# Four-layer transformer on one core: closing layers joined with the projection behind them

**Profile.** The page is one execution under the profiler, slowest core; times in us unless marked ns, Lnnn a source line. Parts: engine busy times, 40 slices in busy tenths (PEclk is TensorE's granted clock), DMA queues, the critical chain, the costliest instruction groups (busy, mean ns, idle before and its releaser), DMA issues. The chain is left out here.

```text
span 4088.3 us, 84716 instructions
## 1 busy us (share of the span) xinstructions
PE 3628.5 (89%) x32526; PEld 2735.4 (67%) x32526; DVE 2350.7 (57%) x5487; ACT 1946.6 (48%) x3116; POOL 983.4 (24%) x1701
## 2 busy tenths in 40 slices
PE   5789998998979998898897999889899799888998
PEld 3468666776657766676665786567676577656776
DVE  6554586655436458665543645856544355585656
ACT  5952356344664336534566432653456642364421
POOL 4502132313210213221321021422232001242212
PEclk7999999998989999999998999999999899999999
DMA  5620000101212000100221200010021120001012
GB/s 186 238 83 32 6 2 4 52 1 55 82 40 85 24 1 2 53 3 1 71 68 48 93 6 1 2 55 1 1 94 50 42 93 6 1 2 45 2 58 95
DMA packets 59505, 182.55 MB, mean 45 GB/s; under 512 B 8534, under 2 KB 10328, under 8 KB 54520
## 3 DMA queue, kind: packets, MB, share of 16 engines
q1 hardware_dynamic: 59128, 177.43, 12.1%
HBM read 148.44 MB, written 28.97 MB: 43 GB/s over the span
## 5 line engine op out<-in xcount | busy, mean ns | idle before, releaser
L788 DVE TENSOR_REDUCE a_MX<-a_S 128x1 f32<-128x512 f32 (+2 forms) x864 | 445.5, 552 | 68.1 <-PE a_S L599 55.6
L732 ACT ACTIVATE a_P<-a_S 128x1024 f32<-128x1024 f32 (+1 forms) x360 | 333.1, 939 | 290.4 <-PE a_S L572 289.9
L1332 ACT ACTIVATE next_a_P<-next_bank 128x1024 f32<-128x1024 f32 (+1 forms) x240 | 225.3, 939 | 238.9 <-PE next_bank L1260 197.9
L595 PE MATMUL a_S<-a_KT,a_QT 96*128 96x512 bf16 (+2 forms) x864 | 284.8, 332 | 42.3 <-DVE a_MX L788 39.7
L572 PE MATMUL a_S<-a_QT,a_KT 99*128 99x128 bf16 (+6 forms) x1680 | 283.2, 276 | 3.8 <-ACT a_P L732 2.6
L2728 POOL TENSOR_TENSOR h_hl<-h_g,h_hh 128x512 fp32r<-128x512 f32 (+1 forms) x102 | 131.1, 1286 | 451.9 <-DVE h_hh L133 451.9
L1339 ACT ACTIVATE next_a_P<-next_a_P 128x1024 f32<-128x1024 f32 (+1 forms) x240 | 231.4, 966 | 0.0
L635 PE MATMUL a_O<-a_P,a_Vh 128*32 128x128 f32 (+1 forms) x5184 | 224.6, 276 | 4.4 <-POOL a_P L336 3.0
L336 POOL TENSOR_SCALAR_AFFINE_SELECT a_P<-a_P 128x128 f32<-128x128 f32 (+2 forms) x360 | 126.3, 363 | 365.2 <-ACT a_P L732 342.8
L1284 PE MATMUL next_bank<-next_a_P,next_a_Vh 128*32 128x128 f32 x3456 | 150.8, 290 | 55.6 <-ACT next_a_P L1339 39.4
L635 PEld LDWEIGHTS a_O<-a_P,a_Vh 128*32 128x32 f32 (+1 forms) x5184 | 182.0, 118 | 24.2 <-issue 11.4
(11 more groups left out here) (1155 smaller groups left out, 10389.7 us busy)
## 6 DMA issues: line engine op xcount, KB each, us to landing
h_shares<-gates SPq DMA_DIRECT2D x48, 256.0 KB, 4.4
f3uph<-cut_wup_h SPq DMA_DIRECT2D x12, 768.0 KB, 6.3
f3upl<-cut_wup_l SPq DMA_DIRECT2D x12, 768.0 KB, 7.7
f_w0f<-tern_w0f SPq DMA_DIRECT2D x6, 1024.0 KB, 6.2
f3dnh<-cut_wdn_h SPq DMA_DIRECT2D x15, 384.0 KB, 3.3
f3dnl<-cut_wdn_l SPq DMA_DIRECT2D x15, 384.0 KB, 3.9
X<-in_x SPq DMA_DIRECT2D x8, 512.0 KB, 3.6
out_tokens<-X SPq DMA_DIRECT2D x8, 512.0 KB, 2.6
```

The source lines that it names most:

```text
L595: last = nc.tensor.matmul(dst, QT[0:ROWS, u, 0, qb * P:(qb + 1) * P], KT[0:ROWS, u if kper else 0, 0, a * P:e * P], start=True, stop=(e <= ...
L732: nc.scalar.activation(Pb[(u * NS + s) % NPB][:, 0:w], src[:, 0:w], ACT.Exp, scale=50.0 if cap else scale).then_inc(exp_done, 1)
L788: nc.vector.tensor_reduce(MX[:, qb, (a // 4):(a // 4) + 1], S1[(u * NC + ci) % 2][:, 0:(e - a) * P], AX.X, ALU.max).then_inc(mx_taken, 1)
L1332: nc.scalar.activation(self.Pb[g % self.NPB][:, 0:w], self.Sp[g % 2][:, 0:w], ACT.Tanh, scale=0.25 / 50.0).then_inc(self.tanh_done, 1)
```

**Starting point.**

| | before |
|---|---|
| median of the runs | 4086.45 us |
| the profiled execution | 4090.05 us, span 4088.3 us |
| TensorE, matmul | 3628.5 us, 89% |
| VectorE | 2350.7 us, 57% |
| ScalarE | 1946.6 us, 48% |
| GpSimd | 983.4 us, 24% |
| mean granted TensorE clock | 0.969 |

**Computes.**

```python
x = _layernorm(x + _L2_attn_ref(x, ...))      # retention; its closing is "c4"
x = _layernorm(x + _L2_ffn_ref(x, ...))       # second softmax attention; closing "c5"
x = _layernorm(x + _L3_attn_ref(x, ...))      # third softmax attention; closing "c6"

def _L2_ffn_ref(x, Wa, Wp, w_std, w_rec):     # 16 heads of 16
    fused = x @ Wb                            # 768 columns: q, k, v  ("p2")
    ...                                       # causal softmax attention ("a2")
    return y @ Wp

def _L3_attn_ref(x, q_proj, k_proj, v_proj, o_proj, q_norm, k_norm):
    k = rmsnorm(x @ k_proj.T, k_norm)         # one k, one v, 8 heads of q ("p3")
    q = rmsnorm((x @ q_proj.T).reshape(B, L, H, HD), q_norm)
    v = x @ v_proj.T
    q, k = apply_rope(q), apply_rope(k)       # norm and rotation ("r3")
    ...                                       # causal softmax attention ("a3")
    return ctx @ o_proj.T
```

**Modification.** The blocks p2 and p3 go; a class `Follow` does their work inside the closing, tile by tile: TensorE projects tile t-4 after the product of tile t, ScalarE moves tile t-5 out of PSUM. For the third attention r3 goes as well: sums, root, inverse, rotation and scaling run by pairs of tiles, pairs 0 and 1 on GpSimd, pairs 2 and 3 on VectorE at the end of the block, and only 12 filler matmuls are left. PSUM banks are redistributed: with `follow` the closing's product banks go from 4 to 3 (c4) and from 3 to 2 (c5), its transpose banks to 2. The closing c5 moves to the other side of the boundary of the two groups of blocks, and the attentions write their result to a resident tile Y0.

```diff
-def project_tokens(nc, core, name, XT, W, outs, squares=None, loads=(), fill=None, arrives=None):
-def norm_rope(nc, core, name, QK, SQ, nh, D, cosw, sinw, eps_in, PT):
...
+class Follow:
...
+    def project(self, pe, t, taken):
+        if t == 0 and self.W_loaded:
+            pe.wait_ge(*self.W_loaded)
+        pe.wait_ge(taken, t + 1)
+        for j, (a, e, pieces) in enumerate(self.parts):
+            n = t * len(self.parts) + j
+            if n >= len(self.banks):
+                pe.wait_ge(self.moved, n - len(self.banks) + 1)
...
+            last.then_inc(self.projected, 1)
+
+    def move(self, act, t):
+        nc = self.nc
+        for j, (a, e, pieces) in enumerate(self.parts):
+            n = t * len(self.parts) + j
+            act.wait_ge(self.projected, n + 1)
+            src = self.banks[n % len(self.banks)]
+            if self.norm:
+                nc.scalar.activation(self.SQ[:, t, :], src[:, 0:self.nh * self.D], ACT.Square)
+            for u, v, f in pieces:
+                last = nc.scalar.activation(f(t), src[:, u:v], ACT.Copy)
+            last.then_inc(self.moved, 1)
+
+    def sums(self, dve, links, g):
+        nc, at = self.nc, self.tiles(g)
+        dve.wait_ge(self.moved, 2 * g + 2)
+        links(nc.vector.tensor_reduce(self.R[:, at, :], self.SQ[:, at, :].rearrange("p t (h d) -> p t h d", d=self.D),
+                                      AX.X, ALU.add))
+        nc.vector.tensor_scalar(self.R[:, at, :], self.R[:, at, :], 1.0 / self.D, 1e-6, ALU.mult,
+                                ALU.add).then_inc(self.summed, 1)
...
+    def gpsimd(self, pool):
+        links = Links(pool, self.p_link)
+        for g in range(2):
+            pool.wait_ge(self.moved, 2 * g + 2)
+            self.rotate(self.nc.gpsimd, links, g)
+            self.normalise(pool, self.nc.gpsimd, links, g)
...
 def close_layer(...)
-        NB = 3 if turning else 4
+        NB = (3 if turning else 4) - (1 if follow else 0)
+        NBT = 2 if follow else NB
...
+        if follow:
+            follow.place(c, name, 2 if turning else 3)
...  # TensorE, turn(t)
-                    if t >= NB:
-                        pe.wait_ge(taken, t - NB + 1)
+                    if t >= NBT:
+                        pe.wait_ge(taken, t - NBT + 1)
...  # TensorE, the loop over tiles and its end
                     if out is None and t >= LAG:
                         turn(t - LAG)
-                if out is None:
+                    if follow and t >= LAG + 2:
+                        follow.project(pe, t - LAG - 2, taken)
+                if follow:
+                    for t in range(NT - LAG, NT):
+                        turn(t)
+                        follow.project(pe, t - 2, taken)
+                    for t in range(NT - 2, NT):
+                        follow.project(pe, t, taken)
+                    if follow.norm:
+                        pe.wait_ge(follow.moved, NT)
+                        core.busy(follow.banks[0], 12)
+                elif out is None:
...  # VectorE
                         take(t - LAG - 2)
+                    if follow and follow.norm:
+                        if t == NT - 2:
+                            follow.sums(dve, flinks, 0)
+                        if t == NT - 1:
+                            follow.inverse(dve, 0)
                 scales(NT - 1)
                 if out is None:
                     for t in range(NT - LAG - 2, NT):
+                        if follow and follow.norm and t == NT - 2:
+                            follow.sums(dve, flinks, 1)
                         take(t)
+                if follow and follow.norm:
+                    follow.inverse(dve, 1)
+                    for g in (2, 3):
+                        follow.sums(dve, flinks, g)
+                        follow.rotate(nc.vector, flinks, g)
+                        follow.inverse(dve, g)
+                        follow.normalise(dve, nc.vector, flinks, g)
...  # ScalarE
                     if t:
                         normalise(t - 1)
+                    if follow and t >= LAG + 3:
+                        follow.move(act, t - LAG - 3)
+                        if follow.norm and t == NT - 1:
+                            follow.root(act, 0)
...  # batch and middle
-                    project_tokens(nc, core, "p3", XT, both("w3"), ...
-                    norm_rope(nc, core, "r3", QK, SQ, 9, 32, *ROPE[1], True, 3)
+                    close_layer(nc, core, "c5", X, XT, identf, eps, dense(YT, W["wp"]), light=True,
+                                turning=(Y0, YT, 4), loads=xt_loads, fill=ring, follow=follow)
...
-            close_layer(nc, core, "c4", X, XT, identf, eps, product, light=True)
+            close_layer(nc, core, "c4", X, XT, identf, eps, product, light=True, follow=follow)
...
-            project_tokens(nc, core, "p2", XT, WS["wa"], ...
```

More of the change, by code:

```diff
@@ L1372, in gpsimd, with __init__, place, tiles @@
         yield from blend(self.project.gpsimd(pool), self.norm.gpsimd(pool), self.attention.gpsimd(pool))
+class Follow:
+    def __init__(self, nc, c, core, name, XT, W, parts, W_loaded=None, norm=None):
+        S = lambda n: core.sem(f"{name}_{n}")
+        self.nc, self.XT, self.W, self.parts, self.W_loaded, self.norm = nc, XT, W, parts, W_loaded, norm
+        self.projected, self.moved = S("projected"), S("moved")
+        if norm:
+            self.QK, self.nh, self.D, self.cosw, self.sinw = norm
+            shape = [P, NT, self.nh * self.D]
+            self.SQ = c.enter_context(sbuf(nc, name + "_sq", shape, F32))
+            self.RT = c.enter_context(sbuf(nc, name + "_rot", shape, F32))
+            self.R = c.enter_context(sbuf(nc, name + "_rms", [P, NT, self.nh], F32))
+            self.summed, self.rooted, self.inverted = S("summed"), S("rooted"), S("inverted")
+            self.v_link, self.p_link = S("v"), S("p")
+    def place(self, c, name, n):
+        self.banks = [c.enter_context(psum(self.nc, f"{name}_f{i}", [P, CH], F32)) for i in range(n)]
+    def project(self, pe, t, taken):
[6 more added lines that the diff above has]
+                pe.wait_ge(self.moved, n - len(self.banks) + 1)
+            mms = [m for k in range(KC) for m in pairs([x[:, k, t * P:(t + 1) * P] for x in self.XT],
+                                                       [w[:, k, a:e] for w in self.W])]
+            for i, (x, w) in enumerate(mms):
+                last = self.nc.tensor.matmul(self.banks[n % len(self.banks)][:, 0:e - a], x, w, start=(i == 0),
+                                             stop=(i == len(mms) - 1))
+            last.then_inc(self.projected, 1)
[10 more added lines that the diff above has]
+            last.then_inc(self.moved, 1)
+    def tiles(self, g):
+        return slice(2 * g, 2 * g + 2)
+    def sums(self, dve, links, g):
[5 more added lines that the diff above has]
+                                ALU.add).then_inc(self.summed, 1)
+    def root(self, act, g):
+        act.wait_ge(self.summed, g + 1)
+        at = self.tiles(g)
+        self.nc.scalar.activation(self.R[:, at, :], self.R[:, at, :], ACT.Sqrt).then_inc(self.rooted, 1)
+    def inverse(self, dve, g):
+        dve.wait_ge(self.rooted, g + 1)
+        at = self.tiles(g)
+        self.nc.vector.reciprocal(self.R[:, at, :], self.R[:, at, :]).then_inc(self.inverted, 1)
+    def rotate(self, eng, links, g):
+        at, D, h2, nq = self.tiles(g), self.D, self.D // 2, self.nh - 1
+        q4 = self.QK[:, :, :].rearrange("p t (h d) -> p t h d", d=D)
+        r4 = self.RT[:, :, :].rearrange("p t (h d) -> p t h d", d=D)
+        for s, (u, v) in enumerate(((0, nq), (nq, self.nh))):
+            for half in range(2):
+                to, other = slice(half * h2, (half + 1) * h2), slice((1 - half) * h2, (2 - half) * h2)
+                step = links if (s, half) == (1, 1) else links.later
+                step(eng.tensor_tensor(r4[:, at, u:v, to], q4[:, at, u:v, other],
+                                       self.sinw[:, at, s, to].unsqueeze(2).broadcast_to([P, 2, v - u, h2]), ALU.mult))
+        for s, (u, v) in enumerate(((0, nq), (nq, self.nh))):
+            step = links if s else links.later
+            step(eng.tensor_tensor(q4[:, at, u:v, :], q4[:, at, u:v, :],
+                                   self.cosw[:, at, s, :].unsqueeze(2).broadcast_to([P, 2, v - u, D]), ALU.mult))
+        links(eng.tensor_tensor(self.QK[:, at, :], self.QK[:, at, :], self.RT[:, at, :], ALU.add))
+    def gpsimd(self, pool):
[4 more added lines that the diff above has]
+            self.normalise(pool, self.nc.gpsimd, links, g)
+    def normalise(self, eng, ops, links, g):
+        eng.wait_ge(self.inverted, g + 1)
+        at = self.tiles(g)
+        q4 = self.QK[:, at, :].rearrange("p t (h d) -> p t h d", d=self.D)
+        links(ops.tensor_tensor(q4, q4, self.R[:, at, :].unsqueeze(3).broadcast_to([P, 2, self.nh, self.D]), ALU.mult))
@@ L1375, in close_layer @@
```

(81 more changed lines are left out.)

**Outcome.** Change in run time: +0.40%.

The changed kernel takes 4102.61 us (median of 10 runs, 4099.83 to 4113.82); the kernel before, in 10 runs beside it, 4087.53 us. The ratio is 1.0040, 95% interval 1.0032 to 1.0048: slower by 15 us, 3.8 us for each of the four batch items. The profiled execution took 4101.8 us, its span is 4100.1 us, 11.8 us above the span of before.

What follows compares the result with a forecast made beforehand. TensorE was taken to limit projections, a VectorE and ScalarE latency chain the closings, VectorE with GpSimd r3. Terms summed to about +0.5 to +1 us an item, 2 to 4 us in all, giving 4088 us; range 4072 to 4106.

Steps and rivals of the forecast that it cites:

- third join: Closing c5 with p3 and r3: 3.4 to 3.9 us a tile, 34 us to last projection, norm about 9 us; even.
- GpSimd's rotation beside VectorE: In the third attention's closing, GpSimd rotates while VectorE still does closing work; 1.5 us an item allowed as cost.
- The granted clock is 1.00 in all of them, so no clock is to be won: In the serial blocks c4, p2, c5, p3 and r3, TensorE's granted clock is already 1.00, so nothing to gain there.
- second join: Closing c4 with p2: tiles 4 to 7 cost 4.6 us each; 32.5 to 33 us against 33.8, gain about 0.7 an item.
- strongest way to slower: GpSimd's rotation stretches VectorE's short operations in the closing's tail and pair 2's rotation: 4 us an item, time 4104 us.
- The moved boundary costs the same where it now stands: The boundary of the two groups of blocks, moved with closing c5, was claimed to cost the same in its new place.

**Why the prediction was right or wrong.**

The forecast was 4088 us, a range of 4072 to 4106 us, and chances of 0.42 for no change and 0.33 for slower. The time is 4102.6 us: inside the range, but slower by 0.40% (0.32 to 0.48), where no change was held likeliest.

The main cause of the loss is the third join (closing c5 with projection p3 and norm r3), and in it a clock that was lost. The change replaces 75 filler matmuls by 12, so that TensorE stands idle for 6.4 to 7.7 us before the third attention begins; the granted clock there falls from 1.00 to 0.65 in the first item and 0.52 in the second, so that most of the stretch lies at the lower of its two levels (1.2 of 2.4 GHz). The 18 fillers with which that attention opens then take 5.1 to 6.0 us in place of 3.4, and its first transposes, in order behind them, start later. This cost 9.0 us over the four items, of the 11.8 us by which the profiled spans differ. GpSimd's rotation beside VectorE costs more in itself, about 12 us as measured below, but the forecast had allowed for half of that and the join saves time too: with the moved boundary, the stretch from the second attention to the third rose by 6.2 us in all. With 44 fillers in place of the 12 the clock was 1.00 and the 9.0 us were gone from that stretch; the time of that whole kernel, 1.0024 of before (1.0007 to 1.0041), does not by itself set it apart from the change. The Trainium skill, page "TensorE: Matmul & The Clock Gate", section "What's actually happening", says that a gate sets this clock to one of these two levels by how busy the engine has been; the trace agrees, in that the clock fell behind the long idle and stayed up behind the fillers.

Point by point:

- "The granted clock is 1.00 in all of them, so no clock is to be won." This is the step that failed. The conclusion was half of one: a clock of 1.00 can be lost, and the diff showed that 63 of the 75 fillers were going. The sum had no term for it; it measured 2.2 us an item. The reading held for the first item alone: in items 2 to 4 of the kernel before the clock averaged 0.96 from c5 to the third attention, and that stretch took 47.1 us in place of 45.6 us.
- The second join (closing c4 with projection p2) was forecast to gain 0.7 us an item, by four tiles of 4.6 us each with 1.4 us of waiting for the low part. The wait measured 1.41 us, the tile 4.81 us, and the join gains nothing: 34.0 us an item in either kernel, and with the second join alone the ratio was 0.9998 (0.9988 to 1.0009). The mechanism was right, the tile undersized by 0.2 us and the whole by about 1 us (32.5 to 33 us had been forecast). Writing the low part ahead of the statistics took 2.7 us an item out of this stretch and brought the kernel back to a ratio of 1.0006 (0.9997 to 1.0016).
- The third join was forecast as even without contention: 34 us to the last projection, 9 us of norm behind it. Measured in the first item: 35.8 us (693.6 to 729.4 us) and 9.8 us (to 739.2 us). Tiles, behind the first, came 3.2 to 4.1 us apart, where 3.4 to 3.9 was forecast; before, c5 ran at 1.7 us a tile. As forecast, the products of tiles 2 to 4 waited for a normalised tile (1.2 to 1.7 us); behind the products of tiles 4 to 7, however, TensorE waited for the low part (1.2 to 2.2 us), a wait that the forecast had only in the second join. The overlap pays with slower tiles what it gains behind them.
- For GpSimd's rotation beside VectorE 1.5 us an item was allowed, on a reading of one VectorE rotation as 2678 ns beside GpSimd and 641 ns without it. No instruction took 641 ns: it is the middle between rotations of 640 elements (1.05 and 2.68 us in the first item) and of 80 (0.23 us), so the allowance had no sound row under it. With GpSimd's part left out (tiles 0 to 3 then have no rotation and scaling) c5 to the third attention took 2.1 to 3.1 us less in the three items in which c5 opened at the same clock in both, and 12.1 us less over all four. The term was too small by a factor of up to two. The strongest way to slower had put it at 4 us and the time at 4104 us. That the time came out there is luck in good part: 9.0 of the profiled 11.8 us are the lost clock's, which that way did not hold.
- "The moved boundary costs the same where it now stands" held for the boundary itself: all engines rest for 1.7 us ahead of c5 (691.9 to 693.6 us), where they rested for 2.2 us behind it (710.4 to 712.6 us). It did not hold for what follows the boundary: in the first 6 us of c5 the clock was 0.51, 0.52 and 0.72 in items 2 to 4, and 1.00 in all four items before. The runs give a price for this only without GpSimd's part, where c5 to the third attention took 44.0 us in item 1, which opened at 1.00, and 44.8 us in item 3, which opened at 0.53.

With both causes taken away at once (no GpSimd part, 36 fillers) the two stretches fell by 11.8 and 9.0 us and the ratio was 1.0000 (0.9987 to 1.0012). Part of the norm is left out there, so this is no better kernel; it shows that the two causes add up and are large enough to cover the loss. The sum is not exact, for the clock also moved where no code had changed: c6 took 4.5 us less over four items after the change, because it opened at a clock of 1.00 in every item, while before it opened at 0.72 in items 2 to 4 (first 6 us). TensorE's idle time ahead of it was 1.0 us each time. What stays open is why the clock falls behind such a short idle at one time and not at another.

**What to carry to other kernels.**

Filler matmuls behave as part of the schedule: when a change removes a block, look for the fillers in it, and at what the next block does first on TensorE, since there a lost clock is paid on the path. Read the granted clock in every repetition of a stage, not in the first alone, and the shapes behind a median before it is used as a price. Joining two blocks gains only where the in-order engine has nothing to wait for in the joined order; find the wait that ends last in each tile before counting overlapped work, and the next one behind it. Work given to GpSimd in order to free VectorE is not free while VectorE still has short operations on the path.

**What the runs showed of the hardware that had not been expected.**

A VectorE instruction of 18 elements per partition was held until GpSimd's instruction ended: in the first item the scaling of pair 2's sums took 1.00 us and ended with GpSimd's addition, within 0.02 us (0.35 to 0.40 us in the other items, where GpSimd's instruction ended sooner), and it took 0.18 us without GpSimd; a one-element step of the closing took 0.95 us in place of 0.16. Not every operation was held: the reduction of the squares took 0.75 us beside GpSimd and without it. In the closing the step that was held:

```profile
720.04 1.54 POOL L1327 TENSOR_TENSOR a3qk<-a3qk,cosw 128x512 f32<-128x512 f32 x2
...
720.37 0.95 DVE L1463 SCALAR_TENSOR_TENSOR c_nm<-c_mv,c_rs 128x1 f32<-128x1 f32 x1
```

The Trainium skill, page "SBUF — State Buffer", section "SBUF: two separate sides", states that the two engines share a pair of ports as an exclusive lock, taken for a whole instruction by whichever starts first, and on VectorE only by some kinds of instruction. The trace agrees in both halves.
